# A pre-norm attention layer on eight cores: another order of loads, stores and calls in its first stage

**Trace summary.** One profiled execution on the slowest core, in us unless ns is written; L12 is line 12 of the kernel. 1 busy time (PEld: TensorE's weight loads), 2 busy tenths in 40 slices (PEclk: granted clock), 3 DMA queues, 4 the chain that ended last, 5 costly groups with the idle time before them and its releaser, 6 DMA issues.

```text
span 398.0 us, 7399 instructions; the slowest of 8 cores (389.2 to 398.0 us)
## 1 busy us (share of the span) xinstructions
PE 335.0 (84%) x2963; PEld 156.4 (39%) x2963; DVE 269.4 (68%) x277; ACT 206.1 (52%) x369; POOL 239.4 (60%) x135
## 2 busy tenths in 40 slices
PE   0799979059999869699999999999999999789783
PEld 0445534024333324244444444444444444435341
DVE  3897944058777765555967877677776852583987
ACT  1466162032221525567767677676776756958120
POOL 7038476227700647596978969789696892746211
PEclk9999999759999996879999999999999999969998
DMA  8994065941499318900051060611605100000002
GB/s 196 296 285 154 21 109 161 193 124 55 93 202 226 114 43 173 184 9 0 2 131 32 19 142 2 130 32 26 135 4 132 28 2 3 2 1 2 0 0 107
DMA packets 19482, 35.50 MB, mean 89 GB/s; under 512 B 1819, under 2 KB 11307, under 8 KB 18808
## 3 DMA queue, kind: packets, MB, share of 16 engines
q1 hardware_dynamic: 19448, 35.02, 37.3%
HBM read 28.69 MB, written 6.29 MB: 88 GB/s over the span
## 4 chain that ended last, share of the span: by engine, by line
PE 58%; DVE 16%; POOL 7%; DMA 6%; ACT 5%; issue 5%; SPq 3%; DVEq 0%; ACTq 0%; POOLq 0%
PE ps L1113 12%; PE ps L1137 12%; PE ps L626 10%; DVE rmax L342 8%; PE ps L612 7%; PE ps L1122 6%; PE ps L326 5%; POOL psum_p L1375 4%; ACT pr L1224 3%; PE ps L854 2%; DMA v_all<-in_wk 2%; DMA k_scr<-pair 2%; SPq L287 2%; POOL pair L730 2%; DMA q_scr<-pair 1%
## 5 line engine op out<-in xcount | busy, mean ns | idle before, releaser
L342 DVE TENSOR_REDUCE rmax<-ps 128x4 f32<-128x2048 f32 x64 | 146.8, 2293 | 60.1 <-PE ps L326 60.1
L1224 ACT ACTIVATE pr<-ps 128x512 f32<-128x512 f32 x256 | 137.7, 601 | 52.9 <-PE ps L1113 52.1
L1375 POOL TENSOR_TENSOR psum_p<-psum_p,pr 128x1024 f32<-128x1024 f32 x55 | 130.4, 2371 | 27.0 <-ACT pr L1224 22.3
L1113 PE MATMUL ps<-qs,ks 97*128 97x256 f16 x512 | 84.2, 284 | 7.6 <-ACT pr L1224 4.4
L1137 PE MATMUL ps<-pr,v_all 128*32 128x256 f32 x1024 | 74.9, 396 | 0.0
L1113 PEld LDWEIGHTS ps<-qs,ks 97*128 97x128 f16 x512 | 39.5, 99 | 57.6 <-ACT pr L1224 29.0
L612 PE MATMUL ps<-xT,wkT 128*128 128x512 f16 x192 | 46.0, 392 | 15.9 <-DVE xT L523 15.7
L626 PE MATMUL ps<-wvT,xT 128*128 128x512 f16 x192 | 44.4, 380 | 0.3 <-issue 0.3
L1137 PEld LDWEIGHTS ps<-pr,v_all 128*32 128x32 f32 x1024 | 27.1, 111 | 25.7 <-issue 14.3
L664 ACT ACTIVATE pair<-by_cos 128x1024 f16<-128x1024 f32 x10 | 10.5, 1054 | 46.9 <-DMA k_scr<-pair 27.9
L612 PEld LDWEIGHTS ps<-xT,wkT 128*128 128x128 f16 x192 | 18.8, 100 | 39.6 <-issue 19.1
(11 more groups left out here) (103 smaller groups left out, 319.8 us busy)
## 6 DMA issues: line engine op xcount, KB each, us to landing
ks<-k_scr SPq DMA_DIRECT2D x21, 512.0 KB, 7.9
k_scr<-pair SPq DMA_DIRECT2D x32, 128.0 KB, 3.1
xin<-in_x SPq DMA_DIRECT2D x2, 1024.0 KB, 13.7
qs<-q_scr SPq DMA_DIRECT2D x6, 256.0 KB, 8.2
km<-k_scr SPq DMA_DIRECT2D x3, 512.0 KB, 5.6
xin<-in_x SPq DMA_DIRECT2D x4, 256.0 KB, 4.0
v_all<-in_wk SPq DMA_DIRECT2D x1, 1024.0 KB, 8.7
tab<-in_cos SPq DMA_DIRECT2D x4, 256.0 KB, 8.2
```

The lines of the kernel that those rows point to most:

```text
L342: dve.tensor_reduce(self.rmax[:, use.u % 2, :, use.qt, use.kb], self.ring.ps[:, RING[0]:RING[0] + HC, :], AX_X, ALU.max).then_inc(self.rin ...
L1113: ins = pe.matmul(ps[:, sc_bank(s, half), i * QH:(i + 1) * QH], ks[load_of(u) % 2][:, h, k * P:(k + 1) * P], qs[:, f, c * HC + h, :], star ...
L1224: act.activation(pr[:, s % NP, half, :], ps[:, sc_bank(s, half), :], ACT.Exp, scale=SM_SCALE).then_inc(ex, 1)
L1375: pool.tensor_tensor(acc, first, pr[:, s % NP, :, :].rearrange("p a n -> p (a n)"), ALU.add).then_inc(ps_p, 1)
```

**Timings so far.**

| what | us |
|---|---|
| median of 3 runs | 399.01 (398.64 to 399.66) |
| the profiled execution, its time | 399.77 |
| its span on the slowest core (core 0) | 398.0 |
| spans of the eight cores | 389.2 to 398.0 |
| TensorE busy with products | 335.0 |
| VectorE busy | 269.4 |
| GpSimd busy | 239.4 |
| ScalarE busy | 206.1 |

**Reference program.**

```python
def reference(x, ctx, W_q, W_k, W_v, W_o, weights, scale, bias):
    # attention on layernorm(x)
    h = layernorm(x)
    Q, K, V = rope(heads(h @ W_q.T)), rope(heads(h @ W_k.T)), heads(h @ W_v.T)
    x = x + merge(softmax(Q @ K.T / sqrt(32)) @ V) @ W_o.T
    # context: 77 rows used as both weights
    x = x + gelu(layernorm(x) @ ctx.T) @ ctx
    # product with signs
    w = where(weights >= 0, 1, -1)
    x = x + clip((layernorm(x) @ w.T) * scale + bias, -100, 100)
    return x
```

**Patch.**

- Blocks of x: partition p now holds tokens 4p to 4p+3 of its block (8 KB in one row of DRAM, where it was four rows of 2 KB), and the turn writes its columns 4 apart in PSUM, which restores the order. Block 0 comes in two transfers for four, and the key weights in two for one; the first block is normalised in two parts.
- The first job's two halves go chunk by chunk; ten products of zeros run ahead on TensorE. Turns of the next block stand one job half later.
- The shifts of the layernorm move from VectorE to GpSimd. The rotary tables get a third buffer. SyncE's order of transfers and the order of calls on ScalarE, VectorE and GpSimd change; the query stacks are loaded behind the last store.
- Gelu writes into PSUM, the loading of its table waits for nothing, and the second context product of the first 256 tokens stands two steps later.

```diff
@@ -108,7 +108,7 @@
     return max(1, 2 * j)
 
 
-TAIL_AT = {("wo", 0): (109, 110), ("xt", 0): (116, 117), ("ctx", 0): (119, 119), ("co", 0): (121, 122)}
+TAIL_AT = {("wo", 0): (109, 110), ("xt", 0): (116, 117), ("ctx", 0): (119, 119), ("co", 0): (123, 124)}
 TAIL_STAGES = (("wo", 0), ("xt", 0), ("ctx", 0), ("co", 0), ("xt", 1), ("ff", 0))
...
 def project(block, sb, sem, ps, ident, v_all, mxs, stacks, late, x, w_dram, ident_in, cos_in, sin_in, q_scr, k_scr):
 
-    x_t = x.rearrange("(n t p) d -> n p t d", t=TB, p=P)
+    x_t = x.rearrange("(n p t) d -> n p t d", t=TB, p=P)
     with ExitStack() as st:
         xin = sb("xin", [P, 2, TB, D], F32, st)
...
-            def load_late():
-
-                sp.wait_ge(turned, CH * NBLK)
-                for i, w in enumerate(w_dram[3:]):
-                    sp.dma_start(xin[:, i, :, :], w).then_inc(late.w_in[i], 16)
...
-                    sp.wait_ge(sin_ok, 2 * n)
+                if n >= NTAB:
+                    sp.wait_ge(cos_ok, 4)
+                    sp.wait_ge(sin_ok, 4)
                 for i, t in enumerate((cos_in, sin_in)):
-                    sp.dma_start(tab[:, n % 2, i, :], t[:, n * BLK:(n + 1) * BLK]).then_inc(tab_in[n % 2], 16)
+                    sp.dma_start(tab[:, n % NTAB, i, :], t[:, n * BLK:(n + 1) * BLK]).then_inc(tab_in[n % NTAB], 16)
 
             def load_x(n):
...
                 sp.wait_ge(stored[q % 2], STORES * (q // 2 + 1))
-                stacks.load_high_keys(sp, 0, JOBS[q][1], JOBS[q][1] + 1)
-
-            for t in range(TB):
-                sp.dma_start(xin[:, 0, t, :], x_t[0][:, t, :]).then_inc(x0_in[t], 16)
+                stacks.load_high_keys(sp, 0, JOBS[q][1])
+            for i in range(X0_PARTS):
+                here = slice(i * X0_TILES, (i + 1) * X0_TILES)
+                sp.dma_start(xin[:, 0, here, :], x_t[0][:, here, :]).then_inc(x0_in[i], 16)
             sp.dma_start(ident[:, :], ident_in).then_inc(id_in, 16)
-            load_weights(1)
+            load_key_weights()
+            load_x(1)
             load_tables(0)
-            load_x(1)
             load_weights(0)
+            load_x(2)
             load_tables(1)
-            load_x(2)
             load_x(3)
             load_weights(2)
+            load_tables(2)
             store(0)
             store(1)
+            load_late(1)
             store(2)
-            load_tables(2)
+            load_tables(3)
             store(3)
+            store(4)
             for i in range(2):
                 sp.wait_ge(stored[i], STORES * 2)
-            stacks.load_high_keys(sp, 0, 0, 1)
-            stacks.load_queries(sp)
-            store(4)
-            load_tables(3)
+            stacks.load_high_query(sp)
+            stacks.load_high_keys(sp, 0, 0)
             store(5)
             high_keys(4)
             store(6)
             store(7)
             high_keys(6)
             store(8)
+            store(9)
             high_keys(8)
-            stacks.load_high_keys(sp, 1, 0, NBLK)
+            load_late(0)
+            stacks.load_queries(sp)
             stacks.load_keys(sp, 0)
-            store(9)
-            load_late()
+            stacks.load_high_keys(sp, 1)
             sp.wait_ge(stored[1], STORES * NJ // 2)
-            stacks.load_high_keys(sp, 2, 0, NBLK)
+            stacks.load_high_keys(sp, 2)
             mxs.store(sp, stacks.qs, 0)
 
...
                     dve.bn_aggr(mv[:, p, t, :], stat[:, p, t, :]).then_inc(aggr, 1)
-                dve.wait_ge(aggr, TB * (n + 1))
-                dve.tensor_scalar(var[:, p, :], mv[:, p, :, 1], EPS, None, ALU.add).then_inc(var_ok, 1)
-
-            def normalise_first():
-                dve.wait_ge(rstd_ok, 1)
-                for t in range(TB):
+                dve.wait_ge(aggr, TB * n + tiles[-1] + 1)
+                dve.tensor_scalar(var[:, p, here], mv[:, p, here, 1], EPS, None, ALU.add).then_inc(var_ok, 1)
+                if n > 0:
+                    dve.tensor_scalar(less[:, p, :], mv[:, p, :, 0], -1.0, None, ALU.mult).then_inc(less_ok, 1)
+            def normalise_first(part):
+                dve.wait_ge(rstd_ok, part + 1)
+                for t in range(part * X0_TILES, (part + 1) * X0_TILES):
                     dve.tensor_scalar(xin[:, 0, t, :], xin[:, 0, t, :], mv[:, 0, t, 0:1], rstd[:, 0, t:t + 1],
                                       ALU.subtract, ALU.mult).then_inc(normed, 1)
...
+            for part in range(X0_PARTS):
+                statistics(0, range(part * X0_TILES, (part + 1) * X0_TILES))
+            for part in range(X0_PARTS):
+                normalise_first(part)
             for c in range(CH):
                 low_weights(1, c)
                 low(0, c)
             statistics(1)
             low_weights(0, 0)
             low_weights(0, 1)
-            shifts(1)
+            rotate(0)
             low_weights(0, 2)
             low_weights(0, 3)
-            rotate(0)
-            statistics(2)
             rotate(1)
             low(1, 0)
+            statistics(2)
             low(1, 1)
-            shifts(2)
             rotate(2)
             low(1, 2)
             low(1, 3)
             rotate(3)
+            low(2, 0)
             statistics(3)
-            low(2, 0)
             low(2, 1)
-            shifts(3)
             rotate(4)
             low(2, 2)
+            low_weights(2, 0)
+            low_weights(2, 1)
             low(2, 3)
             rotate(5)
             low(3, 0)
+            low_weights(2, 2)
             low(3, 1)
             rotate(6)
             low(3, 2)
+            low_weights(2, 3)
             low(3, 3)
             rotate(7)
-            for c in range(CH):
-                low_weights(2, c)
             rotate(8)
             rotate(9)
             early = sum([sum(tile, []) for tile in TILE_USES], [])
...
         def _(pe):
+            def idle_products():
+                zeros = by_cos[:, 0, 0, :].bitcast(F16)
+                pe.wait_ge(idle_ok, 1)
+                pe.wait_ge(x0_in[0], 16)
+                for _ in range(IDLE_FIRST):
+                    pe.matmul(ps[:, 4, :], zeros[:, 0:P], zeros[:, 0:BLK], start=True, stop=True)
+            def turn_tile(n, c, t):
+                into = ps[:, T_BANKS[c], :].rearrange("q (p t) -> q t p", t=TB)
+                return pe.transpose(into[:, t, :], x_raw[n][:, t, c * P:(c + 1) * P], ident[:, :])
+            def turn_first():
+                for t in range(TB):
+                    pe.wait_ge(normed, t + 1)
+                    for c in range(CH):
+                        ins = turn_tile(0, c, t)
...
+                for i, (r, k) in enumerate(SPLITS):
+                    ins = pe.matmul(ps[:, into, :], wT[m][:, r, c, col:col + P], xT[:, k, n, c, :],
+                                    start=(c == 0 and i == 0), stop=(c == CH - 1 and i == 2))
+                return ins
             def job(q, e):
-                m, n, a = JOBS[q]
...
+            def first_job():
+                into = [free_bank(number["J", 0, e]) for e in range(2)]
+                for c in range(CH):
+                    for e in range(2):
+                        ins = job_chunk(0, e, c, into[e])
+                        if c == CH - 1:
+                            ins.then_inc(proj, 1)
 
             def values(i):
...
@@ -630,8 +686,11 @@
                     for use in TILE_USES[i][c]:
                         (mxs.burst if use.kind == "mm" else mxs.turn)(pe, use)
 
+            idle_products()
             pe.wait_ge(id_in, 16)
...
@@ -673,28 +735,28 @@
                 high(0, c)
             high_weights(0)
             normalise(1)
+            high_pair(0)
             high(1, 0)
-            high_pair(0)
             high(1, 1)
+            high_pair(1)
+            high(1, 2)
             normalise(2)
-            high(1, 2)
-            high_pair(1)
             high(1, 3)
             high_pair(2)
             high(2, 0)
+            high_weights(2)
             high(2, 1)
             high_pair(3)
+            high(2, 2)
             normalise(3)
-            high(2, 2)
+            high(2, 3)
             high_pair(4)
-            high(2, 3)
             high(3, 0)
+            high(3, 1)
             high_pair(5)
-            high(3, 1)
             high(3, 2)
+            high(3, 3)
             high_pair(6)
-            high(3, 3)
-            high_weights(2)
             high_pair(7)
             high_pair(8)
             keep(0)
...
+            pool.memset(stacks.ks[0][MR:MR + 1, 0:HC - 1, :], 1.0).then_inc(stacks.ones_ok[0], 1)
+            pool.wait_ge(stacks.ones_ok[0], 1)
+            def inverse_root(n, part=0):
+                here = slice(part * X0_TILES, (part + 1) * X0_TILES) if n == 0 else slice(0, TB)
+                done = part + 1 if n == 0 else X0_PARTS + n
+                pool.wait_ge(var_ok, done)
+                pool.tensor_tensor(rstd[:, n % 2, here], var[:, n % 2, here], power[:, here], ALU.pow).then_inc(rstd_ok, 1)
+                if n > 0:
```

(111 more changed lines are left out.)

39 lines of the change are left out of this document (15 added, 24 removed).

**Outcome.** Run time went down by 4.8%.

The changed kernel takes 379.51 us (median, 378.68 to 381.02) where the kernel before, measured beside it, takes 399.01: a ratio of 0.952, with a 95% interval of 0.947 to 0.957, or 19 us. In some executions, one of the kernel before among them, the cores of a die had a lower granted clock and took longer; they are left out of every time given here.

The account below looks back on a forecast made before the run. TensorE was taken as the bound and, where starved, SyncE's one queue. Sum: 399 - 15 - 1.5 - 2 - 2 - 2 = 376.5, plus a microsecond for new waits: 377.5 us, 8 times in 10 between 371 and 385.

Parts of the forecast that it names:

- The hole is about 15 us, and 1.5 us more for its slow products: TensorE, ten jobs, near 68 to 85 us: about 15 us leave the path, plus 1.5 us from 39 slow products.
- the gaps near 52 us: TensorE: third inverse root behind the low half and the moved high pair close part of 3.5 us: 2 us.
- It leaves because the query loads go behind the last store: SyncE's queue: query loads behind the last store, high queries ahead alone, so about 15 us leave the path.
- The start gives 2 us: Kernel start: key weights in halves and first job by chunks; TensorE's first products had waited for weights at 11.79 us.
- The tail gives 2 us net: Tail: reading PSUM and coming two steps later spare TensorE's 3.20 us wait; 2 us, some lost by later normalisation.
- One microsecond for new waits: Whole kernel: a microsecond allowed for new waits, taking the sum from 376.5 to 377.5 us.
- The other side: First scores: postponed queries, keys and wo, about 5 MB, come late and open an equal hole, 402 us; slower 0.02.

**Why the prediction was right, and where it was not.**

The main cause of the gain is that TensorE's hole in the ten jobs of keys and queries closed: 14.44 us on core 0, 6.03 on core 6, 10.7 in the median of the cores. The jobs took 76.6 us before (median of the cores) and 61.5 after, 15.1 of some 19 us. TensorE's idle time in them fell from 14.3 to 1.8 us; most of the rest goes with slower products, as the granted clock fell with the idle time (0.50 from 75 to 85 us on core 0). The hole was made by two things together: 1.5 MB of query loads, issued ahead of a store of rotated keys, made that store land late; and ScalarE, which works in the order of its calls, waited for that store's buffer (16.70 us on core 0) with the last turned chunk of x still to split behind it.

Time from the first key product to the first scores, medians. The "high pair" is ScalarE's split of rotated keys, the call that waits for the store; the "last chunk" is the turned x that TensorE needs next:

| | loads early | loads late |
|---|---|---|
| changed kernel, high pair ahead of the last chunk | 124.2 | 116.4 |
| changed kernel, last chunk ahead of the high pair | 114.6 | 113.3 |

With either one put back alone 1.3 or 3.1 us return; with both, 10.9. The small numbers are near the noise: two traces of the changed kernel gave 114.1 and 113.3 us, and in the trace with the 3.1 us the granted clock was lower from 20 to 35 us (0.86 for 1.00), ahead of the place of the hole, which by my estimate makes 2 us of them (15 us at 0.86). From the side of the kernel before (130.0) moving the loads alone gave 7.4 us, and ScalarE's order alone (with the value weights' high half moved up as well) 10.8. The two overlap, and each closes most of the hole. Of the 16.7 us between 130.0 and 113.3, 5.8 are left to the rest of the change. Two items of it were seen. TensorE's idle time from 45 to 60 us fell from 2.7 to 1.8 us, also with both parts undone. And in the kernel before with ScalarE's order alone changed, VectorE waited 3.95 us for the fourth rotary tables, which had only two buffers. GpSimd's order, the early value weights, the third buffer of tables and wo ahead of the queries were not tried alone.

Step by step:

- *The hole is about 15 us, and 1.5 us more for its slow products; both leave the path.* Right in kind, too large in size: with the 2 us forecast for the gaps near 52 us that is 18.5 us in this stage. Core 0, whose rows gave the 15 us, did gain 17.7 there, but its hole was the deepest; the median core gained 15.1, and core 5, the slowest afterwards, 13.9.
- *It leaves because the query loads go behind the last store.* This step failed as the whole reason: the loads do make the store late, but moving them was neither needed nor enough. With the loads put back alone in the changed kernel, the jobs took 60.0 us and the time was 380.67 us; moved alone in the kernel before, they gave 389.22. The prediction followed the chain of waits back to the transfers and stopped there; it did not ask which work stood behind the wait on ScalarE, though the diff moved that work ahead. That the forecast for this stage came near is in part luck: the change held a second cure for the same hole. Had it moved the loads alone, 7.4 us would have come where 15 were forecast.
- *The gaps near 52 us close by 2 us.* About half: TensorE's idle time from 45 to 60 us fell from 2.7 to between 1.7 and 1.8 us (medians of the cores). It stayed at 2.7 with the loads alone moved and 2.5 with ScalarE's order alone, so another part of the change gave it.
- *The start gives 2 us.* Wrong: 0.35 us in time, 0.7 in the stage. Halved weight transfers and larger rows did not bring the first product forward (15.5 us before, 15.3 after), since ScalarE splits all key weights before the first chunk of x and so waits for the second half, which landed at 12.99 us (core 5), later than the whole did before (by 11.79, core 0).
- *The tail gives 2 us net, as TensorE no longer waits for two small subtractions behind gelu.* About right in size, 54.3 us before and 51.1 and 52.0 changed (1.6 us over the medians of all kernels with either form), though not as told: TensorE still stands 3.17 us at gelu, now for the exponential behind a second loading of the table. The first small subtraction fell from 2.22 us to 0.29; the second had taken 0.28 before. The Trainium skill, in "GPSIMD Engine Reference", section "1. Specifications", says that GpSimd shares its way into SBUF with VectorE and contends with VectorE's instructions that read two operands from SBUF. The trace agrees: before, with both operands in SBUF, the subtraction ended 0.15 us after GpSimd's addition; now, with one in PSUM, it takes 0.29 us at 327.04 us, in the middle of a GpSimd addition that began at 326.83. The table's load of 1.28 us is the 1283 ns of "ScalarE: Activation LUTs", section "What ACT_TABLE_LOAD costs", in the Trainium skill; the trace agrees.
- *One microsecond for new waits.* None was seen in the ten jobs of the changed kernel. The time came out 2 us above the forecast: in the medians of the cores the ten jobs gave 3.4 us less than their terms and the start 1.8 less, while the tail gave 1.2 more, values and attention, not in the sum, 2.0, and the microsecond for waits was not used. Errors of either sign met in the total.

The other side, a new hole from about 5 MB loaded late, did not come: the values took 52.6 us (53.4 before), and turns into columns 4 apart took 273 ns, as side by side.

**What to carry to other kernels.**

When an engine works in the order of its calls and waits for a buffer, look at what stands behind the wait. If that is work others need now, putting it ahead can be as good as making the wait shorter (here 8.8 us against 5.6), and moves no transfer. Undoing a part alone shows only what the part adds to the rest: where two parts close the same hole, each looks small when undone and large when done alone, so try both ways, and both together. A hole read on the core where it is deepest overstates what the slowest core of the changed kernel gains. Splitting a load in two helps only if the reader starts on the first half and what it does next doesn't need the second.

**What the runs showed of the hardware.**

- Stores of 128 KB on SyncE's queue landed 10.1 us after their issue (median of two) while 1.5 MB of queries were loaded from ScalarE's queue, against 2.1 us in the median of the 32 key stores of the changed kernel.
- Six DMA issues of 256 KB each kept ScalarE for 9.01 us, and SyncE for 6.57 us before and 8.39 with the loads put back.
- Turning into PSUM with the columns 16 bytes apart took as long as side by side: 273 ns in the median.
- A subtraction of 77x128 on VectorE with both operands in SBUF, begun inside an addition on GpSimd, ended 0.15 us after that addition and took 2.2 us, on all eight cores of the kernel before and of the four others with this form of the tail. With nothing on GpSimd beside it, it took 0.28 us, and with one operand in PSUM 0.29, inside such an addition.
